# Gate rows fetched pair by pair through two queues, and the next x ahead of the gated products, in a language-model tower's expert stage

## The chip, the core and the metric

The program runs on one core of one Trainium2 chip. A time is microseconds (us) of that core for one execution of the whole program; the lower, the better. The engines are PE (TensorE, the matrix unit), DVE (VectorE), ACT (ScalarE), POOL (GpSimd) and SP (SyncE, which here only issues DMAs and waits). Each has its own list of instructions, which it works off in order, and they meet only through semaphores.

## The reference

4096 tokens (32 x 128) pass an embedding stage, causal linear attention with 8 heads and a mixture of 8 experts, each stage added to what came before. The change lies in the last:

```
xn     = layer_norm(h) * gamma + beta
logits = xn @ Wr + br                       # 8 experts
w      = softmax(top_k(logits, 2))          # spread to w_full[token, expert], zero elsewhere
for e in range(8):
    hid = gelu(xn @ W1[e] + b1[e])          # 64 -> 128
    y  += (hid @ W2[e] + b2[e]) * w_full[..., e, None]      # 128 -> 64
out = h + y
```

## The kernel before, in words

Tokens go in 8 groups of 512 (`NG` = 8, four tiles of 128), and two groups make a pair `p` that is routed together. Every engine has its order written out by hand as one Python function per engine; nothing is scheduled by a tool. All that follows is the expert stage, the last third of the program.

For a group `g`, PE computes `hidden(g, e)` for each of the 8 experts (two multiplications, for the upper and lower halves of the weights) into `bank[e % 2]`; ACT applies the gelu and writes `hid`. `pair(g, k)` then multiplies experts 2k and 2k+1 by W2: the even expert's 64 outputs land on partitions 0 to 63 of `bank[3 + k]`, the odd one's on 64 to 127, tokens along the free axis. DVE's `gated(g, k)` adds the bias, multiplies by the gates and writes `gy`. `add_pairs` and `add_halves` add the four products, PE's `finish(g)` folds the two halves of partitions and turns tokens back to partitions, and DVE's `finish(g)` adds the residual, after which SP stores the group. For the last group there is no adding on DVE: `finish_last` sums all four products on PE.

Because `gated` has outputs on partitions and tokens on the free axis, the gate of a token must lie on all 64 partitions of its expert. DVE's `route` (17 small steps) computes gates for a pair of groups, PE's `turn_gate(p)` transposes them, ACT's `gT_copy` brings them to SBUF, and SP writes them to `gate_d` in DRAM (`gates_out`). `gates_in(g)` reads them back, each row repeated over 64 partitions, into `gateb[:, g % 2]`: two DMAs of 512 KB, the first for the even experts (partitions 0 to 63), the second for the odd ones. Both raise one semaphore per buffer, so that `gated(g, 0)` waits for all 8 experts' rows. There are two buffers; `gates_in(g)` first waits until group g-2 has been multiplied.

The input of a later group is prepared in the same stretch: ACT's `x_upper`, DVE's `expert_input` (the lower half of a two-part fp16 number), PE's `turn_x`, ACT's `xT_copy`, PE's `logits`. For groups 4 and 5 this happens in pair 0, for 6 and 7 in pair 1. `expert_input(g + 4, 0)` stands behind `gated(g + 1, 0)` in DVE's list.

POOL computes the layer norm's scalars and normalised values (`second_moments`, `expert_normal`). Its last block, for groups 6 and 7, runs while the first gates are fetched; after that it has nothing to do.

A place in PE's list is the counter `n` from 0 to 15 over the two groups of a pair: `turn_gate` of the next pair stands at n = 10, behind `hidden` of that place.

Of the kernel before, what the change touches and what calls it, by code (L numbers as in the profile page):

```python
# [5 lines left out]
P = 128  # L6
# [29 lines left out]
def lm_tower(nc, idx, tables, W, b, gamma, beta, Q, E, fgamma, fbeta, Wr, br, W1, b1, W2, b2, out):  # L36
# [23 lines left out]
    with ExitStack() as ctx:  # L60
# [160 lines left out]
        xt_done = sem("xt_done"); xT_ready = sem("xT_ready"); lg_done = sem("lg_done")  # L221
        tanh_ready = sem("tanh_ready")
        dve_gate = sem("dve_gate"); s_gate_d = sem("s_gate_d")
        s_gate = [sem("s_gate0"), sem("s_gate1")]
        gt_done = sem("gt_done"); gT_ready = sem("gT_ready")
        hid_done = sem("hid_done"); hid_ready = sem("hid_ready"); y_done = sem("y_done")
        gy_ready = sem("gy_ready"); sum_step = sem("sum_step")
# [30 lines left out]
        def _(sp):  # L258
# [33 lines left out]

            def gates_in(g):
                wait(sp, gy_ready, (g - 1) * 4)
                rows = gate_d[g // 2, :, g % 2, :].rearrange("(k a) c -> a k c", a=2)
                for par in range(2):
                    sp.dma_start(gateb[par * D:par * D + D, g % 2, :, :],
                                 rows[par:par + 1, :, :].broadcast_to([D, 4, GC])).then_inc(s_gate[g % 2], 16)

            gates_out(0)  # L300
            gates_in(0)
            sp.wait_ge(s_gate[0], 32)
            gates_in(1)
            for p in range(NG // 2):
                if p + 1 < NG // 2:
# [9 lines left out]
        def _(pool):  # L315
# [176 lines left out]
            second_moments(1, NG // 2, NG - 2)  # L492
            expert_normal(NG - 4)
            expert_normal(NG - 3)
            second_moments(2, NG - 2, NG)
            expert_normal(NG - 2)
            expert_normal(NG - 1)

        @block.vector
        def _(dve):  # L500
# [359 lines left out]
            def gated(g, k):  # L860
                u = g % 2
                dve.wait_ge(y_done, g * 4 + k + 1)
                if k == 0:
                    dve.wait_ge(s_gate[u], 32 * (g // 2 + 1))
                dve.scalar_tensor_tensor(out=gy[:, u, k, :], in0=bank[3 + k][:, :], scalar=b2_f[:, k:k + 1],  # L865
                                         in1=gateb[:, u, k, :], op0=ALU.add, op1=ALU.mult).then_inc(gy_ready, 1)

# [11 lines left out]
            def experts(p):  # L879
                g = 2 * p  # L880

                def routes(x, y):
                    if 0 < p < NG // 2 - 1:
                        for k in range(x, y):
                            route(p + 1, k, bank[2])
                if p == 0:
                    for k in range(ROUTE):
                        route(1, k, bank[2])
                gated(g, 0)
                routes(0, 5)  # L890
                gated(g, 1)
                add_pairs(g, 0)
                routes(5, 10)
                gated(g, 2)
                if g > 0:
                    finish(g - 1, bank[7])
                routes(10, ROUTE)
                gated(g, 3)
                add_pairs(g, 2)
                add_halves(g)  # L900
                gated(g + 1, 0)
                if g + 4 < NG:
                    expert_input(g + 4, 0)
                    expert_input(g + 5, 1)
                gated(g + 1, 1)
                if g + 2 < NG:
                    add_pairs(g + 1, 0)
                gated(g + 1, 2)
                finish(g, bank[7])
                gated(g + 1, 3)  # L910
                if g + 2 < NG:
                    add_pairs(g + 1, 2)
                    add_halves(g + 1)

            for p in range(NG // 2):
                experts(p)
# [3 lines left out]
        def _(act):  # L920
# [199 lines left out]
            for p in range(NG // 2):  # L1120
                more, later = p + 1 < NG // 2, p + 2 < NG // 2
                for n in range(2 * NX):
                    g, e = 2 * p + n // NX, n % NX
                    if n > 0 or p > 0:
                        gelu(g, e)
                    if p == 0 and n == 1:
                        gT_copy(0)
                    if p == 0 and n in (1, 2):
                        xT_copy(1 + n, bank[2])
                    if later and n in (13, 15):  # L1130
                        xT_copy(2 * p + 4 + (n - 13) // 2, bank[2])
                    if more and n == 7:
                        tanh_gap(p + 1)
                    if later and n in (11, 12):
                        x_upper(2 * p + 4 + n - 11, n - 11)
                    if more and n == 10:
                        gT_copy(p + 1)

        @block.tensor
        def _(pe):  # L1140
# [291 lines left out]
                mm.then_inc(fin_done, 1)  # L1432

            def finish_last(g):
                for k in range(4):
                    pe.wait_ge(gy_ready, g * 4 + k + 1)
                    for t in range(TG):
                        mm = pe.matmul(bank[2][:, t * D:(t + 1) * D], gy[:, g % 2, k, t * P:(t + 1) * P], fold[:, :],  # L1438
                                       start=(k == 0 and t == 0), stop=(k == 3 and t == TG - 1))
                mm.then_inc(fin_done, 1)  # L1440

            turn_x(2, 0, bank[2])
# [1 line left out]
            for p in range(NG // 2):  # L1444
                more, later = p + 1 < NG // 2, p + 2 < NG // 2
                for n in range(2 * NX):
# [16 lines left out]
                        pair(g - 1, 3)  # L1463
                    if e % 2 == 1 and e >= 3:
                        pair(g, (e - 3) // 2)
                    if more and n == 10:
                        turn_gate(p + 1)
                    if e == NX - 1 and g > 0:
                        finish(g - 1)
            pair(NG - 1, 3)  # L1470
            finish_last(NG - 1)


# [24 lines left out]
```

## Time and profile before

| | |
|---|---|
| median of three runs | 247.32 us (246.12 to 247.9) |
| the profiled execution | 246.74 us, of which its span (first to last instruction) is 245.0 |
| mean granted clock of TensorE | 0.958 of full speed |
| busy share of the span | PE 91%, DVE 72%, ACT 56%, POOL 32% |
| bytes moved by the gate fetches | 16 DMAs of 512 KB |

The profile shows one execution. PE's busy share is an average over stages; in the expert stage, from about 155 us on, there is one stretch in which PE stands still twice and runs at the lower clock, and then a long one in which it is always busy. The groups of rows further down show both.

### The profile page before, as it was taken

The page shows a single profiled execution, that of the slowest core. Times are in us where ns is not written, and L with a number is a line of the kernel's source. Part 1 is how long each engine was busy: PE and PEld are TensorE (multiplying, and loading weights), DVE is VectorE, ACT ScalarE, POOL GpSimd, SP SyncE. Part 2 cuts the span into 40 slices and gives each one's busy share as a digit, 9 for nine tenths or more (in the row PEclk, how much of TensorE's full clock was granted, in tenths as well). Part 3 has the DMA queues.
Part 4 walks back from the last instruction along what each step waited for, and adds up shares of the span by engine and source line. Part 5 has one row for each costly group of instructions (what it writes and reads, how often), then busy time and mean ns, then how long its engine had stood idle before and what let it go on. Part 6 is the DMA issues. An engine that isn't in the chain of part 4 may idle for free.

```text
span 245.0 us, 3925 instructions
## 1 busy us (share of the span) xinstructions
PE 222.5 (91%) x1255; PEld 93.1 (38%) x1258; DVE 175.3 (72%) x463; ACT 136.9 (56%) x246; POOL 79.3 (32%) x187
## 2 busy tenths in 40 slices
PE   7799988869889999999989999996499999999995
PEld 7445547523233333333242332421152343332335
DVE  5587899579996868886968876447248967966641
ACT  2577761356655555555566536774047667757640
POOL 5422072035363636363698283480000000000000
PEclk9999997589999999999999999997679999999999
DMA  0460000000000000000000000175446454547401
GB/s 17 100 113 3 3 1 3 0 0 0 0 4 0 0 3 0 0 3 1 0 4 1 0 0 3 34 142 147 86 117 127 93 137 102 150 105 174 114 0 43
DMA packets 13939, 11.22 MB, mean 46 GB/s; under 512 B 8526, under 2 KB 9818, under 8 KB 13914
## 3 DMA queue, kind: packets, MB, share of 16 engines
q1 hardware_dynamic: 13534, 10.94, 19.3%
q8 instruction: 10, 0.16, 0.3%
q10 hardware_dynamic: 386, 0.04, 0.1%
q14 instruction: 9, 0.07, 0.1%
HBM read 9.80 MB, written 1.18 MB: 45 GB/s over the span
## 4 chain that ended last, share of the span: by engine, by line
PE 68%; DVE 15%; DMA 7%; ACT 4%; issue 3%; SPq 0%; POOL 0%; DVEq 0%; POOLq 0%; ACTq 0%
PE bank L1271 12%; PE bank L1421 9%; PE bank L1317 8%; PE bank L1258 8%; DMA gateb<-gate_d 6%; PE bank L1243 6%; PE bank L1281 5%; PE bank L1289 3%; PE bank L1430 3%; PE bank L1176 2%; PE bank L1198 2%; PE bank L1145 2%; PE bank L1185 2%; PE bank L1234 2%; PE bank L1438 2%
## 5 line engine op out<-in xcount | busy, mean ns | idle before, releaser
L1109 ACT ACTIVATE hid<-bank,b_f,down 128x512 f32<-128x512 f32 x64 | 47.1, 773 | 26.0 <-PE bank L1317 25.9
L677 DVE TENSOR_TENSOR om<-bank,causal_q 128x512 f32<-128x512 f32 x64 | 40.8, 681 | 6.2 <-PE bank L1258 6.2
L865 DVE SCALAR_TENSOR_TENSOR gy<-bank,b_f,gateb 128x512 f32<-128x512 f32 x32 | 23.8, 748 | 24.5 <-PE bank L1421 18.2
L1421 PE MATMUL bank<-hid,w 128*64 128x512 f32 x128 | 36.4, 648 | 1.8 <-DVE gy L865 1.8
L1012 ACT ACTIVATE qh<-bank 128x512 f16<-128x512 f32 x32 | 19.1, 596 | 22.8 <-PE bank L1243 22.8
L1271 PE MATMUL bank<-om,s 128*64 128x512 f32 x128 | 31.2, 606 | 0.0
L705 DVE TENSOR_TENSOR ql<-bank,qh 128x512 f16<-128x512 f32 x32 | 22.1, 690 | 11.7 <-ACT qh L1012 11.4
L1317 PE MATMUL bank<-xT,w_hi 128*128 128x512 f16 x64 | 25.5, 398 | 0.0
L1317 PE MATMUL bank<-xT,w_lo 128*128 128x512 f16 x64 | 25.2, 394 | 0.0
L1017 ACT ACTIVATE aT<-bank 128x512 f32<-128x512 f32 x32 | 19.1, 598 | 8.2 <-PE bank L1271 8.1
L1258 PE MATMUL bank<-qh,sTm 64*128 64x512 f16 x64 | 22.0, 379 | 1.5 <-DVE om L677 0.8
L1258 PE MATMUL bank<-qh,sTs 64*128 64x512 f16 x64 | 22.2, 379 | 0.0
L1317 PEld LDWEIGHTS bank<-xT,w_hi 128*128 128x128 f16 x64 | 6.7, 105 | 26.2 <-ACT hid L1109 17.9
L1243 PE MATMUL bank<-sTm,q_hi 128*128 128x512 f16 x32 | 13.3, 415 | 3.5 <-DVE ql L705 3.0
L1281 PE MATMUL bank<-aT,eT 128*64 128x512 f32 x64 | 15.5, 605 | 0.2 <-ACT aT L1017 0.2
L1243 PE MATMUL bank<-sTm,q_lo 128*128 128x512 f16 x32 | 13.1, 410 | 0.0
L948 ACT ACTIVATE idx_c<-bank 128x512 bf16<-128x512 f32 x24 | 12.6, 597 | 0.4 <-PE bank L1176 0.4
L1271 PEld LDWEIGHTS bank<-om,s 128*64 128x64 f32 x128 | 7.7, 136 | 12.8 <-issue 11.9
L1258 PE MATMUL bank<-ql,sTs 64*128 64x512 f16 x32 | 12.0, 376 | 0.0
L1258 PE MATMUL bank<-ql,sTm 64*128 64x512 f16 x32 | 12.0, 376 | 0.0
L397 POOL TENSOR_TENSOR mean<-hstats 128x4 f32<-128x4 f32 x6 | 1.2, 205 | 32.5 <-DVE hstats L614 32.5
L1421 PEld LDWEIGHTS bank<-hid,w 128*64 128x64 f32 x128 | 6.6, 139 | 13.2 <-DVE gy L865 7.8
(221 smaller groups left out, 396.7 us busy)
## 6 DMA issues: line engine op xcount, KB each, us to landing
gateb<-gate_d SPq DMA_DIRECT2D x16, 512.0 KB, 6.7
out_dram<-res SPq DMA_DIRECT2D x8, 128.0 KB, 1.9
w_raw<-in_L_ffn_W_dram SPq DMA_DIRECT2D x2, 256.0 KB
q_raw<-in_L_attn_Q_dram SPq DMA_DIRECT2D x2, 128.0 KB, 4.0
w<-in_L_ffn_W_dram SPq DMA_DIRECT2D x1, 256.0 KB
e_raw<-in_L_attn_E_dram SPq DMA_DIRECT2D x1, 128.0 KB
gate_d<-gT SPq DMA_DIRECT2D x4, 32.0 KB, 1.8
hid<-in_itok_BS_dram SPq DMA_DIRECT2D x5, 16.0 KB
```

The lines of the kernel that those rows point to most:

```text
L677: dve.tensor_tensor(om8[:, n, :, :], bank[OM_BANK[n % 4]][:, :].rearrange("p (h t) -> p h t", t=P), causal_q[:, :].unsqueeze(1).broadcast_ ...
L705: dve.tensor_tensor(ql[:, u, n, :], q_bank(g, n)[:, :], qh[:, u, n, :], ALU.subtract).then_inc(q_used, 1)
L865: dve.scalar_tensor_tensor(out=gy[:, u, k, :], in0=bank[3 + k][:, :], scalar=b2_f[:, k:k + 1], in1=gateb[:, u, k, :], op0=ALU.add, op1=ALU ...
L1012: act.activation(qh[:, u, n, :], q_bank(g, n)[:, :], ACT.Copy).then_inc(qh_ready, 1)
L1017: act.activation(aT[:, :, t * P:(t + 1) * P], a_bank(g, t)[:, :].rearrange("p (a t) -> p a t", t=P), ACT.Copy).then_inc(a_ready, 1)
L1109: act.activation(hid[:, e, :], bank[e % 2][:, :], ACT.Gelu, bias=b1_f[:, e:e + 1], scale=down[:, 1:2]).then_inc(hid_ready, 1)
L1243: mm = pe.matmul(q_bank(g, n)[:, :], w[:, n * P:(n + 1) * P], sTm[:, u, :], start=(k == 0), stop=(k == 1))
L1258: mm = pe.matmul(bank[OM_BANK[(2 * t + par) % 4]][:, :], sx[par][r, u, tt], qx[r, u, :, tt], start=(k == 0), stop=(k == 2))
L1271: mm = pe.matmul(a_bank(g, t)[par * D:par * D + D, :], s32[:, u, t, :], om8[:, 2 * t + par, :, :].rearrange("p a t -> p (a t)"), start=Tru ...
L1281: mm = pe.matmul(bank[2][o:o + D, :], eT[:, n, :], aT[:, n, :], start=(n < 2), stop=(n >= 2))
L1317: mm = pe.matmul(bank[e % 2][:, :], w[:, e, :], rhs, start=(k == 0), stop=(k == 1))
L1421: mm = pe.matmul(bank[3 + k][o:o + D, :], w2[:, 2 * k + par, :], hid[:, 2 * k + par, :], start=True, stop=True)
```

## The change

`gates_in(g)` now issues four DMAs of 128 KB on SP, one for the even expert of each pair k, each with a semaphore of its own. The odd experts' four are issued by POOL in a new function `gates_low`: for groups 0 and 1 in front of POOL's last block `second_moments(2, ...)`, for groups 2 to 7 behind everything else. `gated(g, k)` waits for the two rows of its own k alone. SP goes on to group 1 when the second row of group 0 has landed, where it waited for the whole group.

`expert_input(g + 4, 0)` moves in front of `gated(g + 1, 0)` on DVE, and ACT's two `x_upper` and its `gT_copy`, like PE's `turn_gate`, move up by one place of n. For the last group the pairs are now added on DVE (`add_pairs`), and `finish_last` folds two sums in place of four products; PE's `finish(6)` moves behind the last `pair`.

```
             def gates_in(g):
                 wait(sp, gy_ready, (g - 1) * 4)
-                rows = gate_d[g // 2, :, g % 2, :].rearrange("(k a) c -> a k c", a=2)
-                for par in range(2):
-                    sp.dma_start(gateb[par * D:par * D + D, g % 2, :, :],
-                                 rows[par:par + 1, :, :].broadcast_to([D, 4, GC])).then_inc(s_gate[g % 2], 16)
+                for k in range(4):
+                    sp.dma_start(gateb[0:D, g % 2, k, :],
+                                 gate_d[g // 2, 2 * k:2 * k + 1, g % 2, :].broadcast_to([D, GC])
+                                 ).then_inc(s_gate[g % 2][k], 16)

             gates_out(0)
             gates_in(0)
-            sp.wait_ge(s_gate[0], 32)
+            sp.wait_ge(s_gate[0][1], 16)
             gates_in(1)
...
+            def gates_low(g):
+                pool.wait_ge(s_gate_d, 16 * (g // 2 + 1))
+                wait(pool, gy_ready, (g - 1) * 4)
+                for k in range(4):
+                    pool.dma_start(gateb[D:P, g % 2, k, :],
+                                   gate_d[g // 2, 2 * k + 1:2 * k + 2, g % 2, :].broadcast_to([D, GC])
+                                   ).then_inc(s_gate_low[g % 2][k], 16)
+
+            gates_low(0)
+            gates_low(1)
             second_moments(2, NG - 2, NG)
             expert_normal(NG - 2)
             expert_normal(NG - 1)
+            for g in range(2, NG):
+                gates_low(g)
...
             def gated(g, k):
                 u = g % 2
                 dve.wait_ge(y_done, g * 4 + k + 1)
-                if k == 0:
-                    dve.wait_ge(s_gate[u], 32 * (g // 2 + 1))
+                dve.wait_ge(s_gate[u][k], 16 * (g // 2 + 1))
+                dve.wait_ge(s_gate_low[u][k], 16 * (g // 2 + 1))
...
                 add_halves(g)
+                if g + 4 < NG:
+                    expert_input(g + 4, 0)
                 gated(g + 1, 0)
                 if g + 4 < NG:
-                    expert_input(g + 4, 0)
                     expert_input(g + 5, 1)
                 gated(g + 1, 1)
+                add_pairs(g + 1, 0)
+                gated(g + 1, 2)
                 if g + 2 < NG:
-                    add_pairs(g + 1, 0)
-                gated(g + 1, 2)
-                finish(g, bank[7])
+                    finish(g, bank[7])
                 gated(g + 1, 3)
+                add_pairs(g + 1, 2)
                 if g + 2 < NG:
-                    add_pairs(g + 1, 2)
                     add_halves(g + 1)
+                else:
+                    finish(g, bank[7])
...
-                    if later and n in (11, 12):
-                        x_upper(2 * p + 4 + n - 11, n - 11)
-                    if more and n == 10:
+                    if later and n in (10, 11):
+                        x_upper(2 * p + 4 + n - 10, n - 10)
+                    if more and n == 9:
                         gT_copy(p + 1)
...
             def finish_last(g):
-                for k in range(4):
-                    pe.wait_ge(gy_ready, g * 4 + k + 1)
+                for k in range(2):
+                    pe.wait_ge(sum_step, 2 * g + k + 1)
                     for t in range(TG):
-                        mm = pe.matmul(bank[2][:, t * D:(t + 1) * D], gy[:, g % 2, k, t * P:(t + 1) * P], fold[:, :],
-                                       start=(k == 0 and t == 0), stop=(k == 3 and t == TG - 1))
+                        mm = pe.matmul(bank[2][:, t * D:(t + 1) * D], gy[:, g % 2, 2 * k, t * P:(t + 1) * P], fold[:, :],
+                                       start=(k == 0 and t == 0), stop=(k == 1 and t == TG - 1))
                 mm.then_inc(fin_done, 1)
...
-                    if more and n == 10:
+                    if more and n == 9:
                         turn_gate(p + 1)
-                    if e == NX - 1 and g > 0:
+                    if e == NX - 1 and 0 < g < NG - 1:
                         finish(g - 1)
             pair(NG - 1, 3)
+            finish(NG - 2)
             finish_last(NG - 1)
```

DVE's list of before, from the last step of routing pair 1 through groups 0 and 1; `gy<-bank3` is `gated(g, 0)` (bank4 is k = 1, and so on), `yT<-gy` is `add_halves(0)`, `x16<-z,x16` is `expert_input` of groups 4 and 5:

```order
L762 SCALAR_TENSOR_TENSOR gate32<-both,diff2 128x8x8 [waits dve_gate]
L865 SCALAR_TENSOR_TENSOR gy<-bank3,b2_f,gateb 128x512 [waits s_gate0,y_done]
L865 SCALAR_TENSOR_TENSOR gy<-bank4,b2_f,gateb 128x512 [waits y_done]
L871 TENSOR_TENSOR gy<-gy 128x512 [waits gy_ready]
L865 SCALAR_TENSOR_TENSOR gy<-bank5,b2_f,gateb 128x512 [waits y_done]
L865 SCALAR_TENSOR_TENSOR gy<-bank6,b2_f,gateb 128x512 [waits y_done]
L877 TENSOR_TENSOR yT<-gy 128x512 [waits sum_step]
L865 SCALAR_TENSOR_TENSOR gy<-bank3,b2_f,gateb 128x512 [waits s_gate1,y_done]
L711 TENSOR_TENSOR x16<-z,x16 128x4x64 [waits x_hi,xn_ready] x2
L865 SCALAR_TENSOR_TENSOR gy<-bank4,b2_f,gateb 128x512 [waits y_done]
```

The same place on DVE now:

```order
L775 SCALAR_TENSOR_TENSOR gate32<-both,diff2 128x8x8 [waits dve_gate]
L878 SCALAR_TENSOR_TENSOR gy<-bank3,b2_f,gateb 128x512 [waits s_gate_low00,s_gate00,y_done]
L878 SCALAR_TENSOR_TENSOR gy<-bank4,b2_f,gateb 128x512 [waits s_gate_low01,s_gate01,y_done]
L884 TENSOR_TENSOR gy<-gy 128x512 [waits gy_ready]
L878 SCALAR_TENSOR_TENSOR gy<-bank5,b2_f,gateb 128x512 [waits s_gate_low02,s_gate02,y_done]
L878 SCALAR_TENSOR_TENSOR gy<-bank6,b2_f,gateb 128x512 [waits s_gate_low03,s_gate03,y_done]
L890 TENSOR_TENSOR yT<-gy 128x512 [waits sum_step]
L724 TENSOR_TENSOR x16<-z,x16 128x4x64 [waits x_hi,xn_ready]
L878 SCALAR_TENSOR_TENSOR gy<-bank3,b2_f,gateb 128x512 [waits s_gate_low10,s_gate10,y_done]
L878 SCALAR_TENSOR_TENSOR gy<-bank4,b2_f,gateb 128x512 [waits s_gate_low11,s_gate11,y_done]
```

Each gated product has its own two waits, and the first x of the next groups stands between `add_halves(0)` and the first product of group 1.

POOL's list now, around its last block (`z<-h,mean3` and `z<-z,rstd3` are `expert_normal(5)`, `mean3<-stats` begins `second_moments` of groups 6 and 7):

```order
L467 TENSOR_TENSOR z<-h,mean3 128x256
L469 TENSOR_TENSOR z<-z,rstd3 128x256
L500 DMA gateb<-gate_d 64x512 x8
L447 TENSOR_TENSOR mean3<-stats 128x8
L448 TENSOR_TENSOR mean_gap3<-stats 128x8
```

Before, nothing stood between the two; the other 24 of POOL's DMAs follow behind the block.

PE's list of before at n = 9 to 11 of pair 1 (`bank7<-ident,gate32` is `turn_gate(2)`, `bank6<-hid,w2` is `pair(2, 3)` and `bank3<-hid,w2` is `pair(3, 0)`):

```order
L1421 MATMUL bank6<-hid,w2 64x512 x2
L1317 MATMUL bank0<-xT,w1_hi 128x512
L1317 MATMUL bank0<-xT,w1_lo 128x512
L1409 MATMUL bank7<-ident,gate32 64x128
L1317 MATMUL bank1<-xT,w1_hi 128x512
L1317 MATMUL bank1<-xT,w1_lo 128x512
L1421 MATMUL bank3<-hid,w2 64x512 x2
```

The same place on PE now:

```order
L1437 MATMUL bank6<-hid,w2 64x512 x2
L1425 MATMUL bank7<-ident,gate32 64x128
L1333 MATMUL bank0<-xT,w1_hi 128x512
L1333 MATMUL bank0<-xT,w1_lo 128x512
L1333 MATMUL bank1<-xT,w1_hi 128x512
L1333 MATMUL bank1<-xT,w1_lo 128x512
L1437 MATMUL bank3<-hid,w2 64x512 x2
```

The transposition of the gates has moved ahead of one hidden product.

## Rows read from the trace of the kernel before

**Rows 1.** Chain of waits: start, length, what; two of its links.

```profile
157.47 8.21 DMA gateb<-gate_d
...
238.53 3.73 PE bank L1438 x32
```

**Rows 2.** Timeline, DVE, 162 to 187: start, busy, line; idle before and its releaser.

```profile
162.46 0.28 DVE L762 SCALAR_TENSOR_TENSOR gate<-both,diff 128x64 f32<-128x64 f32 x1
165.79 1.41 DVE L865 SCALAR_TENSOR_TENSOR gy<-bank,b_f,gateb 128x512 f32<-128x512 f32 x2 [3.05 <-DMA gateb<-gate_d]
...
170.01 0.69 DVE L877 TENSOR_TENSOR yT<-gy 128x512 f32<-128x512 f32 x1
173.98 0.75 DVE L865 SCALAR_TENSOR_TENSOR gy<-bank,b_f,gateb 128x512 f32<-128x512 f32 x1 [3.28 <-DMA gateb<-gate_d]
174.65 0.75 DVE L711 TENSOR_TENSOR x<-z,x 128x256 f16<-128x256 f32 x2
...
186.51 0.74 DVE L865 SCALAR_TENSOR_TENSOR gy<-bank,b_f,gateb 128x512 f32<-128x512 f32 x1
```

**Rows 3.** Timeline, PE, 162 to 183.

```profile
162.62 1.08 PE L1421 MATMUL bank<-hid,w 128*64 128x512 f32 x4
...
166.60 1.91 PE L1421 MATMUL bank<-hid,w 128*64 128x512 f32 x4 [1.81 <-DVE gy L865]
...
175.12 0.61 PE L1298 MATMUL bank<-ident,x 128*128 128x128 f16 x4 [4.83 <-DVE x L711]
...
182.12 0.38 PE L1317 MATMUL bank<-xT,w_hi 128*128 128x512 f16 x1
```

**Rows 4.** Windows: length, busy (instructions) of PE, PEld, DVE, ACT, POOL; clock, DMA share, GB/s.

```profile
53.00:55.00 2.00, 0.49 (x3) 0.13 (x2) 1.44 (x8) 0.80 (x2) 1.00 (x6) 1.00 0.00 0
166.60:168.40 1.80, 1.80 (x4) 0.23 (x4) 1.77 (x3) 0.00 (x0) 0.00 (x0) 0.53 0.37 119
174.20:178.00 3.80, 2.88 (x10) 0.80 (x11) 1.52 (x4) 0.60 (x1) 0.00 (x0) 0.50 0.50 107
182.00:186.00 4.00, 4.00 (x27) 1.47 (x26) 2.02 (x5) 2.53 (x4) 0.00 (x0) 1.00 0.15 33
```

**Rows 5.** Timeline, SP's queue: gate fetches of groups 0 and 1, and 2.

```profile
156.81 10.13 SPq L297 DMA_DIRECT2D gateb<-gate_d  x4
...
174.07 1.23 SPq L297 DMA_DIRECT2D gateb<-gate_d  x2
```

**Rows 6.** DMA issues: count, KB each, median us from issue to landing.

```profile
out_dram<-res SPq DMA_DIRECT2D x8, 128.0 KB, 1.9
```

**Rows 7.** Windows within the first gate fetch; the last column is GB/s.

```profile
158.75:159.50 0.75, 0.75 (x4) 0.11 (x4) 0.65 (x4) 0.75 (x2) 0.75 (x1) 1.00 0.52 150
...
161.75:162.50 0.75, 0.75 (x4) 0.21 (x3) 0.65 (x4) 0.31 (x3) 0.75 (x1) 1.00 0.99 314
```

**Rows 8.** Timeline, POOL: its longest step, and its last block's ends.

```profile
121.60 2.96 POOL L455 TENSOR_TENSOR rstd<-once,minus_half 128x16 f32<-128x16 f32 x1
...
155.90 0.21 POOL L446 TENSOR_TENSOR mean<-stats 128x8 f32<-128x8 f32 x1 [6.32 <-DVE stats L691]
...
165.34 0.61 POOL L468 TENSOR_TENSOR z<-z,rstd 128x256 f32<-128x256 f32 x1
```

**Rows 9.** Timeline, PE and DVE, second pair of groups.

```profile
193.11 0.39 PE L1317 MATMUL bank<-xT,w_hi 128*128 128x512 f16 x1
...
193.41 0.27 DVE L762 SCALAR_TENSOR_TENSOR gate<-both,diff 128x64 f32<-128x64 f32 x1
...
193.74 0.30 PE L1409 MATMUL bank<-ident,gate 128*64 128x128 f32 x1
...
194.40 1.08 PE L1421 MATMUL bank<-hid,w 128*64 128x512 f32 x4
...
196.80 0.40 PE L1298 MATMUL bank<-ident,x 128*128 128x128 f16 x4 [0.35 <-DVE x L711]
...
201.48 0.38 PE L1317 MATMUL bank<-xT,w_hi 128*128 128x512 f16 x1
```

More of the change, by code:

```diff
@@ L223, in lm_tower @@
         dve_gate = sem("dve_gate"); s_gate_d = sem("s_gate_d")
-        s_gate = [sem("s_gate0"), sem("s_gate1")]
+        s_gate = [[sem(f"s_gate{u}{k}") for k in range(4)] for u in range(2)]
+        s_gate_low = [[sem(f"s_gate_low{u}{k}") for k in range(4)] for u in range(2)]
         gt_done = sem("gt_done"); gT_ready = sem("gT_ready")
```

## The prediction

> **What bounds the kernel now.** I read the chain of waits first, for what set the end. In the expert stage it runs through two gate fetches (8.21 us for the first [rows 1]) before it comes back to PE. The timeline of DVE shows what they hold up. Routing of pair 1 ends at 162.74 (162.46 and 0.28); then DVE stands 3.05 us, until both halves of group 0's gates have landed, and its first gated product starts at 165.79; for group 1 it stands 3.28 us, until 173.98, and the two x steps for groups 4 and 5 are queued behind that product [rows 2]. PE's timeline shows the echo: `pair(1, 0)` needs a bank that the first gated product frees and waits 1.81 us until 166.60; `turn_x(4)` waits 4.83 us for x, until 175.12; the first product of group 2 starts at 182.12 [rows 3]. The third view is the granted clock. PE does this stretch at or near the lower level of 1.2 GHz, 0.53 and 0.50, after it had stood still; from 182 on it is at 2.4 GHz and busy 4.00 us of 4.00 [rows 4]. So up to 182 the gates bind, after that PE, and a change of the fetch can win only in the first stretch.
>
> **The gates of groups 0 and 1.** I compute the time of the same product of group 2 anew. SP's first issue is at 156.81 and one issue takes 0.62 (1.23 for two [rows 5]), so four take 2.5. A transfer of 128 KB lands 1.9 us after its issue begins [rows 6]. Alone, the even rows would be there between 158.7 and 160.6. The other bound is today's pace of the whole: both halves together landed at 165.68 [rows 1], and with a quarter of the bytes in each quarter of the time from 158 on, pair k lands at 159.9, 161.8, 163.8 and 165.7. They are needed from 162.8 to 165.5: the last product stands 2.2 us, itself and two sums of 0.69, ahead of the 167.68 worked out below. By either bound at most 0.2 us is waited. Bytes moved at 150 GB/s while the first half alone was in flight and at 314 in the middle of the fetch, where the tail of one half can run beside the head of the other [rows 7]; two queues at once make such overlap the rule, so I lean to the early end.
>
> **DVE.** With the gates there, the first product starts at 162.77. Four products, one pair sum, another and `add_halves` took from 165.79 to 170.70 [rows 2], that is 4.91 us without a gap; now they end at 167.68. The fourth product needs `pair(0, 3)`, ready at 163.70 [rows 3]. Then comes x for group 4, half of 0.75 [rows 2], done at 168.06.
>
> **PE.** `pair(1, 0)` no longer waits and starts at 164.79 (166.60 less 1.81). From here pair 1 shows the same sequence at full clock: from `pair(3, 0)` at 194.40 to the point where PE was ready for the next x, 196.80 less 0.35, are 2.05 us, and from that x to the next group 4.68 (196.80 to 201.48) [rows 9]. So PE is ready for `turn_x(4)` at 166.84, gets x at about 168.1, waits 1.26, and reaches group 2 at 172.8 in place of 182.12. **That is 9.3 us.** ACT's x step now comes one gelu earlier, and that gelu later by it; the 1.26 us in which PE stands hide this. Were x to come earlier than I say, up to 1.26 more could be won.
>
> **POOL's issues are the unknown.** No row shows a DMA issued by POOL. From below: an issue costs SP 0.62. From above: POOL's longest step is 2.96 [rows 8]. POOL takes 0.61 for a step on 128x256 [rows 8], where DVE takes 0.69 for twice the elements [rows 2], so I take SP's issue and half as much again, 0.9, nearer to the row of the same kind of instruction. What hangs on it, called c: POOL starts when the gates are in DRAM, at 156.8, issues eight, then does its last block (155.90 to 165.95, that is 10.05 [rows 8]), which stood idle before and now is pushed back by 0.9 + 8c, and only then issues the rows of group 2. These land at 156.8 + 8c + 10.05 + c + 1.3, the 1.3 being the store's 1.9 less an issue. They are needed by `gated(2, 0)`, 4.4 us after group 2's start (186.51 less 182.12 [rows 2, 3]), at 177.2. So there is no wait up to c = 1.0, and each further tenth costs 0.9 us: DVE works without a gap from there to the end of routing, for which PE waits in `turn_gate(2)`. At 0.9 they land at 176.25. For groups 0 and 1, 0.9 is harmless (the last odd rows of group 0 land near 161.7). The block's own products, x of groups 6 and 7, are wanted near 187 (196.80 less 9.3) and done at 174. From group 3 on POOL has four issues in 9.7 us (two groups from 182.12 to 201.48 [rows 3, 9]).
>
> The Trainium skill has a price for this. Its page "DMA: Bandwidth & Descriptors" (Specifications) puts the first byte at about 1 us on GpSimd's path against about 0.6 on SyncE's; by c = 1.0 as an estimate from it, the sum stays what it is, at the edge. No run here shows it yet.
>
> **`turn_gate` one place earlier.** In pair 1 routing ends at 193.68 and the transposition starts at 193.74, while PE was free for it at 193.11 [rows 9]. PE used most of these 0.63 us for one hidden product; now it waits. I charge 0.45 each for pairs 1 and 2 (bounds 0 and 0.63). In pair 1 the wait for x of 0.35 [rows 9] goes, since x is now ahead of a gated product; left is 0.1 there and 0.45 in pair 2, **0.5 us lost**. In pair 0 routing ends before PE comes there, so nothing.
>
> **The last group.** `finish_last` took 3.73 us for 32 multiplications as the profile counts them [rows 1]; it keeps half, **1.87 us won**. The added pair sum on DVE (0.69) and the last product (0.75) take 1.44 and lie beside `finish(6)`, moved behind the last pair, and the first half of `finish_last`: 16 multiplications at 0.117, 1.87. Were that cover gone, at most 1.44 would come back.
>
> **The sum**: 9.3 + 1.9 - 0.5 = 10.7 off the profiled execution's 246.74, or 236.0; that execution lies 0.6 under the median of 247.32, so I predict 236.6, own range 235.2 to 238.
>
> **Rivals.**
> POOL's issues dearer: with c from 1.05 to 2.2 the low rows of group 2 come 9 (c - 1.0) late, giving 237 to 247. For it: POOL is the slower engine in the rows above; against: the only issues of such a transfer that the trace has take 0.62. Chance 0.19.
>
> Slower than before, by the same mechanism past a point: at c = 2.2 the delay of 10.8 eats the gain, and the 24 issues behind the block become the bound, since four take 8.8 us of a group's 9.7. At 2.96 the last row lands at 156.8 + 23.7 + 10.05 + 71.0 + 1.3 = 262.9; with some 5 us for products, fold and store, about 270. For it there is only that POOL has steps this long. Chance 0.06.
>
> The clock falls again: before, it fell around a stand of 1.81 us; my 1.26 us near 167 is shorter, and at 53 to 55 us PE was busy only 0.49 of 2.00 and kept 1.00 [rows 4]. If it falls, a stretch like the 3.80 us at 0.50 [rows 4] costs half its length, 1.9, and one twice as long 3.8: 238.5 to 240.4. Chance 0.09.
>
> The transfers: today's pace, and each of eight DMAs with a start of its own, say 0.3 us, half of SP's issue; the last rows of group 0 then come 2.4 to 2.6 us late, 239. The rate in rows 7 speaks against it. Chance 0.04. The Trainium skill stands behind this rival: in "DMA: Bandwidth & Descriptors" (Rules for kernel authors) it says of two transfers to disjoint partition halves "Don't bother — they serialize", and that spreading DMAs over engines brings no bandwidth. By it the late bound above holds; the 314 GB/s beside 150 do not agree with it.
>
> The change doesn't do what it says: if the odd rows land as late as both halves do now, only the last group's 1.9 less 0.5 remains, and the x of group 4, which then comes at 171.1 (170.70 and 0.4) in place of 175.12: about 242. POOL's list of instructions speaks against it. Chance 0.02.
>
> **How the numbers follow.** The forecast has 0.60. The range 234.5 to 241.5 takes in the clock, the transfers and c up to 1.5 (4.5 us late); it leaves out the dearer POOL (0.07), slower (0.06) and what is better than I think (0.04). About 1% (2.5 us) is what a measurement of this kernel tells from no change. Faster by over 1%: the forecast, the clock, the transfers, the last rival and POOL up to c = 1.9, 0.91; within: 0.03; slower: 0.06.
>
> **What would show it.** Right: DVE's first product near 162.8, no wait for `gateb` longer than 0.5, one wait of PE near 1.3 for x and none of several us, clock 1.00 throughout, group 2 near 173, `finish_last` near 1.9. Wrong: a wait of DVE for `gateb` of group 2, POOL's issues over 1 us each, PE waiting over 1 us in `turn_gate(2)`, or a clock under 1 after 165.

## The result and the profile after

| | before | after |
|---|---|---|
| median of four runs (lowest to highest) | 247.22 us (246.12 to 247.9) | 238.05 us (236.36 to 240.23) |
| ratio after to before, 95% interval | | 0.961 (0.954 to 0.968) |
| the profiled execution, its span | 246.74, 245.0 us | 238.32, 236.5 us |
| mean granted clock | 0.958 | 0.983 |

The change makes the kernel 3.9% faster. Runs of the same code differ by up to 4 us ahead of the first store of gates (it starts between 153.9 and 158.5 us in the executions profiled here), so stretches are counted below from that store, from which on after and its repetition after_again agree to 0.03 us, while medians move by a microsecond and more.

SP's queue before, the store from which its stretches are counted:

```profile
155.01 0.48 SPq L289 DMA_DIRECT2D gate_d<-gT  x1
```

SP's queue after: the store of the gates (L290), then the even experts' rows.

```profile
156.92 0.48 SPq L290 DMA_DIRECT2D gate_d<-gT  x1
158.72 6.88 SPq L297 DMA_DIRECT2D gateb<-gate_d  x8
```

POOL's timeline after: the odd rows of groups 0 and 1, the last step of its block, then group 2.

```profile
159.00 4.48 POOL L500 DMA_DIRECT2D gateb<-gate_d  x8 [7.51 <-DMA gate_d<-gT]
...
174.31 0.61 POOL L469 TENSOR_TENSOR z<-z,rstd 128x256 f32<-128x256 f32 x1
174.87 2.18 POOL L500 DMA_DIRECT2D gateb<-gate_d  x4
```

POOL issued eight in 4.48 us, 0.56 each, less than SP's 0.62 in [rows 5]. DVE's timeline after:

```profile
164.41 0.30 DVE L775 SCALAR_TENSOR_TENSOR gate<-both,diff 128x64 f32<-128x64 f32 x1
164.58 1.40 DVE L878 SCALAR_TENSOR_TENSOR gy<-bank,b_f,gateb 128x512 f32<-128x512 f32 x2
...
168.79 0.69 DVE L890 TENSOR_TENSOR yT<-gy 128x512 f32<-128x512 f32 x1
169.40 0.42 DVE L724 TENSOR_TENSOR x<-z,x 128x256 f16<-128x256 f32 x1
169.74 0.74 DVE L878 SCALAR_TENSOR_TENSOR gy<-bank,b_f,gateb 128x512 f32<-128x512 f32 x1
...
181.14 0.75 DVE L878 SCALAR_TENSOR_TENSOR gy<-bank,b_f,gateb 128x512 f32<-128x512 f32 x1 [0.24 <-issue]
```

The two waits of about 3 us for `gateb` [rows 2] are gone: the first gated product follows routing at once, and that of group 1 follows x. One short stand of 0.24 is left at `gated(2, 1)`. PE's timeline after:

```profile
166.63 1.08 PE L1437 MATMUL bank<-hid,w 128*64 128x512 f32 x4
...
169.88 0.40 PE L1314 MATMUL bank<-ident,x 128*128 128x128 f16 x4 [1.15 <-DVE x L724]
...
174.56 0.38 PE L1333 MATMUL bank<-xT,w_hi 128*128 128x512 f16 x1
...
186.51 0.30 PE L1425 MATMUL bank<-ident,gate 128*64 128x128 f32 x1 [0.89 <-DVE gate L775]
...
205.82 0.30 PE L1425 MATMUL bank<-ident,gate 128*64 128x128 f32 x1 [0.56 <-DVE gate L775]
...
231.78 1.95 PE L1454 MATMUL bank<-fold,gy 128*128 128x64 f32 x16
```

Where PE stood 1.81 and 4.83 us [rows 3] before group 2, it stands 1.15 once, and group 2 starts 17.64 us after the store (174.56 less 156.92) where it was 27.11 (182.12 [rows 3] less 155.01). `turn_gate(2)` and `turn_gate(3)` now wait 0.89 and 0.56. The windows (their length first, then PE's busy time; the clock is the third number from the end) show the clock at 1.00, and PE busy 5.00 of 5.00 but for the one that holds its wait for x:

```profile
160.00:165.00 5.00, 5.00 (x29) 1.36 (x26) 4.22 (x18) 3.79 (x7) 4.60 (x12) 1.00 0.93 255
165.00:170.00 5.00, 3.85 (x20) 0.98 (x17) 4.90 (x9) 4.35 (x8) 4.32 (x8) 1.00 0.81 171
170.00:175.00 5.00, 5.00 (x39) 2.46 (x38) 3.63 (x6) 2.53 (x4) 4.68 (x7) 1.00 0.33 108
```

The list of DMA issues on the page after (last number: median us from issue to landing):

```profile
gateb<-gate_d SPq DMA_DIRECT2D x32, 128.0 KB, 4.2
gateb<-gate_d POOLq DMA_DIRECT2D x32, 128.0 KB, 4.0
```

### The profile page after: what moved, and what is told of

Its sections match the earlier page's. It is cut to its first block, busy times and chain, and to the rows that moved or that the text cites. A ratio compares the mean times of both kernels' runs of the same rounds, so it can differ in the third digit from the quotient of the medians.

```text
span 236.5 us, 3976 instructions
## 1 busy us (share of the span) xinstructions
PE 218.5 (92%) x1242; PEld 92.0 (39%) x1242; DVE 176.8 (75%) x465; ACT 136.8 (58%) x246; POOL 97.7 (41%) x219
## 4 chain that ended last, share of the span: by engine, by line
PE 68%; DVE 17%; DMA 5%; ACT 4%; issue 3%; ACTq 0%; SPq 0%; POOL 0%; DVEq 0%; POOLq 0%
PE bank L1287 12%; PE bank L1274 8%; PE bank L1437 8%; PE bank L1259 7%; PE bank L1333 7%; PE bank L1297 5%; DMA gateb<-gate_d 4%; PE bank L1305 4%; PE bank L1161 3%; PE bank L1192 3%; DVE gy L878 3%; PE bank L1446 2%; PE bank L1214 2%; PE bank L1201 2%; PE bank L1250 2%
## 5 line engine op out<-in xcount | busy, mean ns | idle before, releaser
L1437 PE MATMUL bank<-hid,w 128*64 128x512 f32 x128 | 34.5, 617 | 0.2 <-ACT hid L1125 0.2
L500 POOL DMA_DIRECT2D gateb<-gate_d x32 | 16.9, 543 | 38.4 <-DVE gy L878 22.2
L1333 PE MATMUL bank<-xT,w_hi 128*128 128x512 f16 x64 | 24.5, 383 | 0.0
L1333 PE MATMUL bank<-xT,w_lo 128*128 128x512 f16 x64 | 24.3, 379 | 0.0
```

Of the source, the lines that this page charges most:

```text
L1333: mm = pe.matmul(bank[e % 2][:, :], w[:, e, :], rhs, start=(k == 0), stop=(k == 1))
L1437: mm = pe.matmul(bank[3 + k][o:o + D, :], w2[:, 2 * k + par, :], hid[:, 2 * k + par, :], start=True, stop=True)
```

## The experiments

All stretches in this table are differences of two starts in the timelines of the run's profiled execution: from the first store of gates to `turn_x(4)` and to group 2's first hidden product, from there to group 4's, to group 6's, and to DVE's last `res`. The first two rows are the kernels themselves. The ratios of whole runs give 0.2 to 1.6 us less than the stretches do, in every row that has one: the profiled execution of before had a mean clock of 0.958, its other runs 0.958 to 0.972, so it may have lost more to the clock than most, which is not shown, as only it has a trace.

| run | store to x of group 4 | store to group 2 | 2 to 4 | 4 to 6 | 6 to the last result | store to the last result | ratio to before |
|---|---|---|---|---|---|---|---|
| before | 20.11 | 27.11 | 19.36 | 18.19 | 22.61 | 87.27 | 1 |
| after | 12.96 | 17.64 | 19.64 | 18.62 | 20.95 | 76.85 | 0.961 |
| gates_only | 13.60 | 18.28 | 19.70 | 18.19 | 22.62 | 78.79 | 0.969 (0.963 to 0.975) |
| x_only | 15.81 | 21.92 | 21.38 | 18.19 | 22.62 | 84.11 | 0.988 (0.983 to 0.994) |
| one_queue | 13.12 | 17.80 | 19.67 | 18.61 | 20.95 | 77.03 | 0.963 (0.956 to 0.970) |
| halves_two_queues | 16.13 | 22.37 | 19.31 | 18.62 | 20.94 | 81.24 | 0.982 (0.975 to 0.989) |
| halves_held | 15.55 | 21.77 | 21.94 | 18.62 | 20.95 | 83.28 | 0.989 (0.982 to 0.997) |
| pe_fed | 19.93 | 24.61 | 19.35 | 18.19 | 22.61 | 84.76 | 0.995 (0.991 to 1.000) |
| pool_late | 12.94 | 17.62 | 33.50 | 18.62 | 20.95 | 90.69 | one run |
| turn_back | 12.94 | 17.62 | 19.17 | 18.18 | 20.95 | 75.92 | one run |
| x_before_sums | 11.64 | 16.31 | 19.19 | 18.19 | 20.94 | 74.63 | 0.952 (0.947 to 0.958) |
| after_again | 12.95 | 17.63 | 19.65 | 18.63 | 20.94 | 76.85 | 0.960 (0.954 to 0.967) |
| one_queue_best | 11.79 | 16.47 | 19.17 | 18.20 | 20.94 | 74.78 | 0.950 (0.944 to 0.956) |

**One part of the change at a time.** The first run is the kernel before with the new fetch alone (`gates_in`, `gates_low` and the waits of `gated` from the diff ahead). The second is the kernel before with x alone:

```
                 add_halves(g)
-                gated(g + 1, 0)
                 if g + 4 < NG:
                     expert_input(g + 4, 0)
+                gated(g + 1, 0)
+                if g + 4 < NG:
                     expert_input(g + 5, 1)
...
-                    if later and n in (11, 12):
+                    if later and n in (10, 11):
```

> The kernel before with the new fetch of the gates alone; x, turn_gate and the last group stand as before. Measure: from the first store of the gates to the first hidden product of group 2, 27.1 us before and 17.6 after. My theory (the fetch carries the gain, x in front is worth one gated product): the first gated product starts within 0.3 us of the end of routing, x of group 4 comes one product of 0.75 us later than after and PE waits for it about 1.9 us where it waited 1.15; the measure is 18.3 to 19.1, turn_gate(2) has no wait, the tail stays long; about 238 to 239.5 for a before of 247.2. Rival (only both edits together help, because x waits behind group 1's product): PE still waits over 3 us for x, the measure is 21 or more, 241 to 244.

> The kernel before with x of group 4 in front of the first gated product of group 1 (and ACT's two x steps one place earlier), gates fetched as before. My theory (each of the two edits takes away a wait of its own): the two waits for the gates of about 3 us stay, x of group 4 is done near 0.4 us behind add_halves(0), PE waits about 1 us for it where it waited 4.83, and x of group 5, still behind group 1's product, costs about 1 us more; the measure from the gates' store to group 2 goes from 27.1 to 22 to 23.5; 243 to 244. Rival (the gates bind all of it, x in front is worth nothing by itself): the measure stays above 26, 246.5 to 247.5.

PE's timeline in gates_only has one wait for x, as expected (1.9), and no other above 0.41 in the stretch:

```profile
171.96 0.40 PE L1311 MATMUL bank<-ident,x 128*128 128x128 f16 x4 [1.85 <-DVE x L724]
```

The fetch alone wins 8.83 of the 9.47 us up to group 2, and x in front of the product adds 0.64 to it. Missed was that `turn_gate(2)` still waits 0.36 there. PE's timeline in x_only:

```profile
165.88 1.08 PE L1422 MATMUL bank<-hid,w 128*64 128x512 f32 x4 [1.55 <-DVE gy L865]
...
170.37 0.40 PE L1299 MATMUL bank<-ident,x 128*128 128x128 f16 x4 [2.44 <-DVE x L711]
...
174.21 0.40 PE L1299 MATMUL bank<-ident,x 128*128 128x128 f16 x4 [1.28 <-DVE x L711]
```

and the next wait of its DVE for gates:

```profile
183.40 0.75 DVE L865 SCALAR_TENSOR_TENSOR gy<-bank,b_f,gateb 128x512 f32<-128x512 f32 x1 [2.46 <-DMA gateb<-gate_d]
```

With the slow fetch left as it was, x in front still wins 5.19 us up to group 2, since the wait for gates is then no longer in front of x. The rival, that it is worth nothing by itself, falls. PE waits 2.44 for the first x, though, where I had expected about 1. Of the 5.19, 4.30 are the earlier x; from x to group 2 the clock stays at 1.00, which wins 2.17, and the wait for group 5's x takes 1.28 of that back. It gives 2.02 back in the next pair (21.38 against 19.36), which I had not expected: group 2 is reached sooner, but its gates are not, and DVE waits 2.46 for them. The two edits are not additive: 8.83 and 5.19 overlap by 4.55, since both take away the same stand of PE for x.

**What of the fetch counts: the split or the second queue.** one_queue has all 128 KB fetches on SP; halves_two_queues has one 512 KB fetch for each half, on a queue each, and as before only the first product of a group waits for them; halves_held is that with group 1's odd half held back.

```
                 for k in range(4):
-                    sp.dma_start(gateb[0:D, g % 2, k, :], ...)          # and gates_low on POOL
+                    for par, done in enumerate((s_gate, s_gate_low)):   # one_queue
+                        sp.dma_start(gateb[par * D:par * D + D, g % 2, k, :], ...).then_inc(done[g % 2][k], 16)
...
+                sp.dma_start(gateb[0:D, g % 2, :, :], ...)              # halves_two_queues
+                pool.dma_start(gateb[D:P, g % 2, :, :], ...)
...
             gates_low(0)
+            pool.wait_ge(s_gate_low[0][0], 16)                          # halves_held
             gates_low(1)
```

> The kernel after, with all eight 128 KB fetches of a group issued by SP, the even and the odd expert of each pair in turn, none by POOL. My theory (the split by pairs is what counts, the second queue adds little): eight issues at 0.60 us are out 4.8 us after the first; the last rows of group 0 come up to 0.5 us late, those of group 1 in time; the measure from the gates' store to group 2 is 17.4 to 18.4, and POOL's last block comes 4.5 us earlier without effect; 237.5 to 239. Rival (two queues are what makes the fetch fast): at the 150 GB/s of one transfer alone, group 0's last pair lands 2 us or more late and group 1's first as well; measure 20 to 22, 240 to 243.

> The kernel after, with one 512 KB fetch per half of the partitions: SP issues the even experts' half, POOL the odd ones', and only the first product of a group waits for them. My theory (the split by pairs counts): a half issued at 159 lands no sooner than about 165 to 167 because two groups' bytes compete, so the first gated product waits 1 to 2.5 us and group 1's again up to 1; measure 19 to 21, 239.5 to 242. Rival (the second queue counts, splitting does not): both halves are there by 164.6, no wait over 0.3, measure within 0.4 of 17.6, 237.5 to 238.5.

> The run halves_two_queues with group 1's odd half held back: POOL waits until group 0's odd half has landed, as SP does for the even half, so that group 0's 1 MB is alone on the two queues. In halves_two_queues the first product waited 2.77 us, and group 1's bytes, issued by POOL at once, were in flight too. Theory (the wait there is competition: bytes of both groups share the engines): group 0's halves are there 5.5 to 7 us after the first issue in place of 8.8, the first product waits 0 to 0.9, and from the store to group 2 it takes 17.7 to 20. Rival (a 512 KB transfer takes its time whatever runs beside it, or two run one after the other; only smaller transfers come sooner): the first product waits 2.3 to 3.1 as with one queue, 21.5 to 23. If so the split into pairs is what brings the gates in time, not the second queue.

In one_queue SP's sixteen issues follow one another, and DVE's first product stands directly behind routing:

```profile
156.37 10.06 SPq L298 DMA_DIRECT2D gateb<-gate_d  x16
```

```profile
162.01 0.28 DVE L764 SCALAR_TENSOR_TENSOR gate<-both,diff 128x64 f32<-128x64 f32 x1
162.16 1.40 DVE L867 SCALAR_TENSOR_TENSOR gy<-bank,b_f,gateb 128x512 f32<-128x512 f32 x2
```

Its stretch to group 2 is 0.16 longer than after's, and its whole 0.18. The second queue is worth no more than that. In halves_two_queues the first product waits almost as long as before (2.77, where I had expected 1 to 2.5; 3.05 in [rows 2]):

```profile
164.47 1.41 DVE L877 SCALAR_TENSOR_TENSOR gy<-bank,b_f,gateb 128x512 f32<-128x512 f32 x2 [2.77 <-DMA gateb<-gate_d]
```

PE there stands 2.70 for x and goes on at the lower clock (0.50 from 170 to 172): from x to group 2 it takes 6.24 in place of 4.68, and without these 1.56 the 22.37 would lie within the 19 to 21 of my theory:

```profile
170.02 0.61 PE L1313 MATMUL bank<-ident,x 128*128 128x128 f16 x4 [2.70 <-DVE x L722]
```

halves_held takes group 1's odd half out of the way, and the wait is still 2.51. POOL's timeline there shows when the first half had landed:

```profile
156.90 0.94 POOL L499 DMA_DIRECT2D gateb<-gate_d  x1 [7.51 <-DMA gate_d<-gT]
165.20 0.63 POOL L499 DMA_DIRECT2D gateb<-gate_d  x1 [7.37 <-DMA gateb<-gate_d]
```

```profile
165.03 1.41 DVE L878 SCALAR_TENSOR_TENSOR gy<-bank,b_f,gateb 128x512 f32<-128x512 f32 x2 [2.51 <-DMA gateb<-gate_d]
```

The odd half landed 8.0 us after its issue, the even one 5.9 (both from its DMA issues in that stretch), so together they come hardly sooner than two halves on one queue. So the rival named there holds: competition with group 1's odd half is not the reason. SP did send group 1's even half when group 0's had landed; whether the odd half would be sooner without that was not tried. (Its 21.94 in the next pair holds a wait of 2.53 for group 2's halves; POOL's block was held back too.) What brings the gates in time is the split. It does two things: a product waits for its own quarter of the bytes alone, and all eight rows of group 0 have landed 7.3 us after the first issue (7.4 in one_queue), where the two halves of before took 8.9. In after the last of them landed at 166.0 (issued at 160.9, 5.1 to landing), 1.4 us after the first product began, so a single wait for all eight would still have held it up by about that much, about half of the 3.05; this is read from the landings, no run has the small fetches with one wait.

**The clock by itself.** pe_fed is the kernel before, with products on PE that nobody reads:

```
+            def feed(n):
+                for i in range(n):
+                    pe.matmul(bank[2][:, :], w1_hi[:, 0, :], xT[:, GC:2 * GC], start=True, stop=True)
...
+                    if p == 0 and n == 11:
+                        feed(7)
+                    if p == 0 and n == 13:
+                        feed(28)
```

> The kernel before, with 35 products on PE that nobody reads (7 ahead of pair(1, 0), 28 ahead of turn_x(4), 128x512 fp16 into a free bank, some 0.22 us each), so that PE doesn't stand while it waits for the gates and for x. All waits for data stay. My theory (2.3 of the 9.5 us that the change won are not waiting but the lower clock that PE went to while it stood): the clock stays at 1.00 through the stretch, x of group 4 still comes 20.1 us after the first store of the gates, and from there to group 2 it takes 4.7 to 4.9 in place of 7.00; the measure from the store to group 2 falls from 27.1 to 24.8 to 25.2; about 2 us off the whole. Rival (what takes 7.00 us there is itself waiting, or the added products cost what they save): the measure stays at 26.8 to 28.

DVE's and PE's timelines and two windows of pe_fed:

```profile
167.03 1.41 DVE L865 SCALAR_TENSOR_TENSOR gy<-bank,b_f,gateb 128x512 f32<-128x512 f32 x2 [2.77 <-DMA gateb<-gate_d]
...
175.32 0.75 DVE L865 SCALAR_TENSOR_TENSOR gy<-bank,b_f,gateb 128x512 f32<-128x512 f32 x1 [3.39 <-DMA gateb<-gate_d]
```

```profile
176.46 0.40 PE L1298 MATMUL bank<-ident,x 128*128 128x128 f16 x4 [0.53 <-DVE x L711]
```

```profile
171.00:174.00 3.00, 3.00 (x15) 1.36 (x14) 0.90 (x2) 0.24 (x1) 0.00 (x0) 1.00 0.85 205
174.00:177.00 3.00, 2.47 (x15) 1.10 (x15) 1.42 (x3) 0.11 (x1) 0.00 (x0) 1.00 0.04 16
```

x comes as late as before (19.93 and 20.11), but from x to group 2 it takes 4.68 in place of 7.00. The waits for the gates are 2.77 and 3.39 (3.05 and 3.28 before [rows 2]) and 2.50 us are won, so of the 9.47 us of the change 2.3 are the clock and 7.15 (20.11 less 12.96) the earlier x. This holds for the profiled executions; whole runs show 0.995 of before, which is 1.2 us and at the edge of no change.

**POOL's lateness.** pool_late delays the odd rows of group 2:

```
             expert_normal(NG - 1)
+            for i in range(16):
+                pool.tensor_tensor(hn[:, :, :], sn[:, :, :], sn[:, :, :], ALU.mult).then_inc(late, 1)
+                pool.wait_ge(late, i + 1)
             for g in range(2, NG):
                 gates_low(g)
```

> The kernel after, with 16 products of 128x256 that nobody reads on POOL (0.61 to 0.7 us each, 10 to 11 in all) between its last block and the issues of group 2's odd rows. My theory (POOL's rows of group 2 were in time, but with little to spare, and DVE has no slack behind them): DVE waits 8 to 10.5 us for gateb of group 2, turn_gate(2) is late by nearly as much, and from group 2's start to x of group 6 it takes 22 to 25 us in place of 14.97; 246 to 249. Rival (there was room for several us, as the forecast had it by a margin of 9 us for each us of issue below 1.0, so with 0.56 some 4 us): DVE waits 6 to 7, 243 to 245. A third (DVE's idle times behind it take it up): under 3 us in the end, under 241.

POOL, DVE and PE of pool_late, each from its own timeline:

```profile
171.96 11.82 POOL L511 TENSOR_TENSOR hn<-sn 128x256 f32<-128x256 f32 x16
184.07 4.22 POOL L501 DMA_DIRECT2D gateb<-gate_d  x8 [0.29 <-POOL hn L511]
```

```profile
187.00 0.75 DVE L882 SCALAR_TENSOR_TENSOR gy<-bank,b_f,gateb 128x512 f32<-128x512 f32 x1 [10.60 <-DMA gateb<-gate_d]
```

```profile
194.57 0.42 PE L1429 MATMUL bank<-ident,gate 128*64 128x128 f32 x1 [11.87 <-DVE gate L779]
```

The first issue of group 2 comes 30.05 us after the store (184.07 less 154.02), in after 17.95 (174.87 less 156.92): 12.10 later. DVE waits 10.60. So after had 1.50 us to spare, not 4 or more, and behind that nothing absorbs a delay. The rivals with more room fall. The whole costs 13.86 in that pair (33.50 against 19.64), and from group 2 to the next x it takes 28.58, not my 22 to 25 (14.97 in after). PE's wait grew by 10.98 (11.87 less 0.89); for the rest, 2.88, the trace shows PE's products after the wait at the lower clock (0.50 from 194 to 198, 0.65 to 202).

**`turn_gate` back.**

```
-                    if more and n == 9:
+                    if more and n == 10:
                         gT_copy(p + 1)             # and the same for turn_gate(p + 1) on PE
```

> The kernel after, with turn_gate and gT_copy back at n = 10. My theory: the waits of PE in front of turn_gate(2) and turn_gate(3), 0.89 and 0.56 after, become 0.36 or less and 0; group 2's start to x of group 6 falls from 14.97 to about 14.5, the next pair by 0.4 to 0.6; about 1 us off the sum of the stretches. In pair 0 the transposition moves behind one hidden product and the store of pair 1's gates comes 0.5 us later, which nobody waits for. Rival (the wait only moves, to x or to the next gated product): the same stretches stay within 0.2.

PE's timeline of turn_back:

```profile
184.09 0.30 PE L1425 MATMUL bank<-ident,gate 128*64 128x128 f32 x1 [0.35 <-DVE gate L775]
...
202.92 0.30 PE L1425 MATMUL bank<-ident,gate 128*64 128x128 f32 x1
```

The waits became 0.35 and none, the stretches 0.47 and 0.44 shorter, 0.93 in all; the first stretch kept its 17.62. The earlier place bought nothing in pair 0 and cost in the other two.

**The best version.** x moves up once more, `turn_gate` and `gT_copy` go back except in pair 0:

```
                 gated(g, 3)
-                add_pairs(g, 2)
-                add_halves(g)
                 if g + 4 < NG:
                     expert_input(g + 4, 0)
+                add_pairs(g, 2)
+                add_halves(g)
                 gated(g + 1, 0)
...
-                    if more and n == 9:
+                    if more and n == (9 if p == 0 else 10):
```

> The kernel after, with expert_input(g + 4, 0) moved further up, directly behind gated(g, 3) and so ahead of the pair sum and add_halves (1.38 us of DVE), and turn_gate at n = 10 except in pair 0. My theory (what is left of the wait for x, 1.15 us, is only x's place on DVE): PE doesn't wait for x of group 4 at all or under 0.1, the measure from the store to group 2 falls from 17.6 to 16.4 to 16.7, and turn_gate gives another 0.5 to 1.0 in pairs 1 and 2; 1.6 to 2.1 us less than after, 0.952 to 0.956 of before. Rival (the sums that are now behind x hold finish(0) and bank 3, so that PE waits there instead): the measure stays within 0.4 of 17.6, and the gain is 0.5 to 1.

> The kernel after itself, unchanged, so that the next two have it on the same chip. 236 to 239, 0.958 to 0.966 of before.

> The run x_before_sums with all eight fetches of a group on SP, as in one_queue. My theory (the second queue is worth nothing here, also when the first x comes 1.3 us sooner): from the first store to the last result 74.6 to 75.0 us as in x_before_sums (74.63); 0.952 to 0.956 of before, and 1 to 2 us under after_again. Rival (with the slack of x gone, SP's sixteen issues of 0.6 us bind, and rows of group 1 come late): DVE waits 0.5 us or more for gateb of group 1, 75.5 to 77.

DVE's and PE's timelines of x_before_sums:

```profile
165.78 0.42 DVE L724 TENSOR_TENSOR x<-z,x 128x256 f16<-128x256 f32 x1
166.11 0.69 DVE L884 TENSOR_TENSOR gy<-gy 128x512 f32<-128x512 f32 x1
```

```profile
166.41 0.39 PE L1314 MATMUL bank<-ident,x 128*128 128x128 f16 x4
```

PE no longer waits for x; x and group 2 come 1.32 and 1.33 us sooner than after's. From the store to the last result it is 2.22 less than after (74.63 against 76.85), and the runs say 0.952 of before. The same with SP alone gives 74.78 and, beside after_again on the same chip, 233.92 us against 237.11 in the median. The rival on SP's issues falls: no wait of DVE for gates appears. So the faster version needs neither POOL's issues nor, outside pair 0, the moved transposition.

## Why the prediction was right

The forecast was 236.6 with 234.5 to 241.5; the median is 238.05, and 237.11 in after_again. The first of them lies just above the forecast's own range of 235.2 to 238. By its steps, from store to last result:

| step | forecast | measured |
|---|---|---|
| group 2 sooner | 9.3 | 9.47 |
| of it, what PE still waits for x | 1.26 | 1.15 |
| pairs 1 and 2 lose by `turn_gate` | 0.1 and 0.45 | 0.28 and 0.43 |
| the last group wins | 1.87 | 1.66 |
| sum | 10.7 | 10.42 |

The `turn_gate` term was sized well: turn_back wins 0.47 and 0.44 where I charged 0.45 for each.

The mechanism was the right one: DVE goes from routing into the products, x follows `add_halves(0)`, and the clock stays at 1.00 up to PE's last product. The runs show each link apart: the fetch (gates_only), the place of x (x_only, x_before_sums) and the clock (pe_fed). Of the profiled execution's 238.32 against a forecast of 236.0, 0.28 are the sum and 1.91 the start, which came later ahead of the first store (156.92 and 155.01); turn_back, with the same code up to there, had 154.52, so this is not the change's.

Four steps were sized or reasoned wrongly, and did little harm or cancelled, which is luck:

- **POOL's issues and landings.** I took 0.9 for an issue, with SP's 0.62 as the lower bound, and 2.2 from POOL's issue to landing. Issues cost 0.56, below that bound, and by them alone there should have been 3 us more room (9 times 0.34). But the first odd row of group 2 landed 2.9 after its issue (4.0 is the median of all 32, where the store of the same size that I took it from [rows 6] takes 1.9), and POOL's block took 11.4 (from the last issue's end, 163.48, to 174.92) where it had 10.05 [rows 8]; it now runs beside DVE's products, but that these slow it was not tried. The forecast left about 1 us of room (177.2 less 176.25); pool_late measures 1.50: the errors cancelled. The store's 1.9 was too short for group 0 too. Both rows of its first pair were there 4.3 us after the first issue, not the 1.9 to 3.1 of my two bounds, and were in time because routing ended 1.7 later still.
- **Two queues.** I leaned to the early end because two queues would make overlap the rule, from the 314 GB/s in [rows 7]. The page "DMA: Bandwidth & Descriptors" of the Trainium skill (Rules for kernel authors) says that two transfers to disjoint partition halves share the same engines and that spreading over issuing engines doesn't help. In time the runs agree: two whole halves on two queues left 2.51 to 2.77 of the 3.05 us, and one queue lost 0.18. The rival built on that rule, that the last rows come 2.4 us late, did not come: it took today's pace and a start of its own for each DMA, but the eight rows together landed sooner than the two halves of before (7.3 us after the first issue, and 8.9). There was no wait of DVE for `gateb` in group 0 or 1 with either.
- **Pair 1.** I credited the x wait of 0.35 that goes. gates_only, where that wait stays, loses 0.34 between groups 2 and 4, and turn_back, without it, wins 0.19 on before. A stand of 0.24 to 0.26 in DVE's `gated(2, 1)`, new in every kernel that fetches per pair on small DMAs, can account for most of what is missing.
- **Lateness at group 2.** The rival's price of 9 us for each us of issue above 1.0 counted waiting alone. In pool_late the low clock came with the wait, and 2.88 us on top of 10.98.

Open is what the 0.24 is. The profile names no releaser ("issue"); in pool_late the gates come 12 us later and the stand is the same 0.24, so it isn't a landing. The two kernels with whole halves, in which only a group's first product waits for gates, don't have it.

## What to carry to other kernels

Let a consumer wait for the piece that it uses, and send that piece first; here a second queue didn't replace that. Before paying for a faster transfer, look at what is queued behind the wait: moving x ahead of the waiting product took 5 us out of that stretch with the transfer as slow as ever, part of it by the clock, which stayed up, though the next wait for gates took 2 us back. And sum two edits only if they remove different stands: here 8.83 and 5.19 made 9.47.

## What was not expected of the hardware

**A stand can cost more than its length.** Products that nobody reads, put into PE's waits, kept the granted clock at 1.00 and won 2.50 us while x came within 0.2 us of where it came before. PE's clock didn't fall after every such stand: x_only stood 1.55 and 2.44 us and its transposition after that took 0.40, that of halves_two_queues after 1.60 and 2.70 took 0.61; halves_held, after 1.24 and 2.48, turned x in 0.40 and then ran at 0.50 from 172 to 174.

**A chain can name a transfer that nobody waited for.** The chain of waits after has these links (start, length, what):

```profile
159.22 3.98 DMA gateb<-gate_d
...
163.71 5.47 DMA gateb<-gate_d
```

The second ends at 169.18, just ahead of x at 169.40, and reads as if the gates of group 1 still set the time. But DVE's timeline shows no idle time there, and with x two sums further up (x_before_sums) group 2 came 1.33 us sooner with the same fetch.
